# Reordering a fused state-space, attention and expert kernel: step amplitudes on VectorE, wo's gram behind the third scores, half of wo's low half on GpSimd

## What was changed

TensorE's exponent and angle products are interleaved, and its last two angle products come earlier. The products of steps and amplitudes move from GpSimd to VectorE, and VectorE's and ScalarE's lists of the state-space stage are reordered. In attention, wo's gram is issued behind the third scores instead of behind the first, with the first two value products ahead of it. Of wo's eight blocks, VectorE still makes the low part of four. For the other four, GpSimd multiplies raw by the scale in place and subtracts the high part. ScalarE makes the last high part behind the second probabilities.

```diff
@@ sp
-            sp.wait_ge(lo_o, KB)
+            sp.wait_ge(lo_o, 4)
+            sp.wait_ge(lo_pool, 4)
             sp.dma_start(raw[:, :, :], D["wf"]).then_inc(ld_f, 16)
@@ tensor
             exponents(0)
+            exponents(1)
             pe.wait_ge(stat_ready, 2)
             angles(0)
-            exponents(1)
+            exponents(2)
             angles(1)
-            for i in range(2, 9):
-                exponents(i)
+            exponents(3)
+            exponents(4)
             angles(2)
+            exponents(5)
+            exponents(6)
+            angles(3)
+            exponents(7)
+            exponents(8)
+            angles(4)
             exponents(9)
-            angles(3)
-            angles(4)
...
             turned(1)
+            angles(10)
             pe.wait_ge(xfT_ready, 1)
             total(2, 0, 3)
             kernels(2)
-            angles(10)
+            angles(11)
             kernels(3)
             turned(2)
-            angles(11)
             turned(3)
...
             maxima_scores(0)
+            v_product(0)
+            maxima_scores(1)
+            v_product(1)
+            maxima_by_head(0)
+            maxima_scores(2)
             pe.wait_ge(ld_o, 64)
             gram(3, raw[:, :, :], 0, 8, bank("gram3")[1])
-            maxima_scores(1)
+            maxima_scores(3)
             total(3, 3, 1, pj[0])
-            v_product(0)
-            maxima_by_head(0)
-            maxima_scores(2)
-            maxima_scores(3)
-            v_product(1)
+            v_product(2)
             maxima_by_head(1)
-            v_product(2)
             v_product(3)
             maxima_scores(4)
...
-                pe.wait_ge(lo_o, (4, 8)[half])
+                pe.wait_ge((lo_o, lo_pool)[half], 4)
@@ scalar
             tokens(0)
+            whole_turns(10)
             tokens(1)
+            position_sines(6)
+            step_sines(3)
             steps_copy(2)
-            whole_turns(10)
-            position_sines(6)
+            whole_turns(11)
             steps_copy(3)
-            whole_turns(11)
-            step_sines(3)
             tokens(2)
...
             def high_o(n):
                 k = slice(2 * n, 2 * n + 2)
-                if n == 0:
+                if n < 2:
                     act.wait_ge(scale_ready, 2)
-                A(wo[:, 0, k], raw[:, k, :], ACT.Copy, scale=scale[:, 3:4]).then_inc(hi_o, 1)
+                    A(wo[:, 0, k], raw[:, k, :], ACT.Copy, scale=scale[:, 3:4]).then_inc(hi_o, 1)
+                else:
+                    act.wait_ge(scaled_o, 2 * n - 2)
+                    A(wo[:, 0, k], raw[:, k, :], ACT.Copy).then_inc(hi_o, 1)
...
-            for n in range(KB // 2):
-                high_o(n)
             v_copy(0)
+            high_o(0)
+            high_o(1)
+            high_o(2)
             v_copy(2)
             act.wait_ge(fac_ready, 1)
             probabilities(0)
             probabilities(1)
+            high_o(3)
             inverses(0)
@@ gpsimd
-            def step_amplitudes(gr):
-                pool.wait_ge(g_sin, gr + 1)
-                gp.tensor_tensor(fr[:, gr % 2], fr[:, gr % 2], ampG[:, gr, :].unsqueeze(1).broadcast_to([P, 2, 512]), ALU.mult).then_inc(g_amp, 1)
...
             position_amplitudes(1)
-            step_amplitudes(1)
             position_amplitudes(2)
             position_amplitudes(3)
             position_amplitudes(4)
-            step_amplitudes(2)
             position_amplitudes(5)
             position_amplitudes(6)
-            step_amplitudes(3)
             position_amplitudes(7)
...
+            def scaled(k):
+                if k == 4:
+                    pool.wait_ge(scale_ready, 2)
+                gp.tensor_scalar(raw[:, k, :], raw[:, k, :], scale[:, 3:4], None, ALU.mult).then_inc(scaled_o, 1)
+            def low_o(k):
+                pool.wait_ge(hi_o, k // 2 + 1)
+                gp.tensor_tensor(wo[:, 1, k], raw[:, k, :], wo[:, 0, k], ALU.subtract).then_inc(lo_pool, 1)
...
-            for n in range(4):
+            for k in range(4, KB):
+                scaled(k)
+            for k in range(4, 6):
+                low_o(k)
+            attention_lo(0)
+            for k in range(6, KB):
+                low_o(k)
+            for n in range(1, 4):
                 attention_lo(n)
@@ vector
+            def step_amplitudes(gr):
+                dve.wait_ge(g_sin, gr + 1)
+                v.tensor_tensor(fr[:, gr % 2], fr[:, gr % 2], ampG[:, gr, :].unsqueeze(1).broadcast_to([P, 2, 512]), ALU.mult).then_inc(g_amp, 1)
-            for i in range(EARLY - 1):
+            for i in range(EARLY):
                 fractions(i)
...
-            fractions(EARLY - 1)
...
             channels(0)
             fractions(5)
+            step_amplitudes(1)
             fractions(6)
+            channels(1)
             square_sums(slice(0, 2), 1)
-            channels(1)
+            fractions(7)
             square_sums(slice(2, 3), 2)
-            fractions(7)
             fractions(8)
+            step_amplitudes(2)
+            channels(2)
+            fractions(9)
+            fractions(10)
             scales(1, slice(0, 3), WBITS)
-            fractions(9)
-            channels(2)
-            fractions(10)
             token_sums(0)
+            step_amplitudes(3)
             fractions(11)
+            channels(3)
             token_sums(1)
-            channels(3)
...
             queries_of_texts(1)
+            maxima(1)
+            queries_of_texts(2)
+            maxima(2)
+            maxima_split(0)
             square_sums(slice(3, 4), 3)
-            maxima(1)
             scales(2, slice(3, 4), WBITS, pj[0])
...
-            queries_of_texts(2)
-            maxima_split(0)
-            low_o(0)
-            maxima(2)
-            low_o(1)
             maxima(3)
             queries_of_texts(3)
+            maxima_split(1)
+            low_o(0)
+            maxima(4)
+            low_o(1)
             low_o(2)
-            low_o(3)
-            maxima_split(1)
-            low_o(4)
-            low_o(5)
-            maxima(4)
-            low_o(6)
             maxima(5)
             maxima_split(2)
-            low_o(7)
+            low_o(3)
             maxima(6)
```

More of the change, by code:

```diff
@@ L50 @@
     ("mean0 qk4a qk1a qk3a gram3 O0 O2 first", 1), ("mean1 qk4b qk1b qk3b v23 R0 maxT3 O4", 0),
-    ("var0 qk0a qk2a v01 maxT1 O1 O3 O5", 2), ("var1 qk0b qk2b maxT0 maxT2 R1 R3 R5", 3))]
+    ("var0 qk0a qk2a v01 O1 O3 O5", 2), ("var1 qk0b qk2b maxT0 maxT1 maxT2 R1 R3 R5", 3))]
 LATE = " ".join(f"mean{b + 2} gate{b} var{b + 2} logitT{b} routT{b} in{b}0 in{b}1 in{b}2 os{b}0 os{b}1 os{b}2" for b in range(CH)).split()
@@ L196, in fusion_kernel @@
             sem(n) for n in ("gram_full", "diag_ready", "tot_full", "scale_ready", "fac_ready"))
-        hi_kv, lo_k, lo_v, hi_q, lo_q, hi_o, lo_o, sign_done = (
-            sem(n) for n in ("hi_kv", "lo_k", "lo_v", "hi_q", "lo_q", "hi_o", "lo_o", "sign_done"))
+        hi_kv, lo_k, lo_v, hi_q, lo_q, scaled_o, hi_o, lo_o, lo_pool, sign_done = (
+            sem(n) for n in ("hi_kv", "lo_k", "lo_v", "hi_q", "lo_q", "scaled_o", "hi_o", "lo_o", "lo_pool", "sign_done"))
         set_up, init = sem("set_up"), sem("init")
```

## The program it belongs to

```python
def tok(log_dt, C, B, inv_A_real, A_imag, L):     # C is the input x
    dt = exp(log_dt); A = -exp(inv_A_real) + 1j * A_imag
    dtA = A * dt[:, None]
    Cc = B * C * (exp(dtA) - 1.0) / A
    V = exp(dtA[:, :, None] * arange(L))
    return 2.0 * einsum('chn,hnl->chl', Cc, V).real
h = concatenate([tok(...), txt], axis=1)           # 128 + 32 tokens, 1024 wide
h = h + attention(layernorm(h), Wq, Wk, Wv, Wo)    # causal, rotary, 32 heads on 8 kv heads
h = h + ffn(layernorm(h), ...)                     # xf * in_scale @ sign(W).T * out_scale + bias
```

## Baseline

| | us |
|---|---|
| time, median of 3 runs (range) | 263.33 (262.27 to 263.54) |
| time of the profiled execution | 264.2 |
| its span, slowest of 8 cores | 262.2 |
| busy PE / DVE / ACT / POOL | 198.1 / 185.9 / 115.4 / 79.8 |

### One profiled run, no edit

The page is one execution under the profiler, slowest core; times in us unless marked ns, Lnnn a source line. Parts: engine busy times, 40 slices in busy tenths (PEclk is TensorE's granted clock), DMA queues, the critical chain, the costliest instruction groups (busy, mean ns, idle before and its releaser), DMA issues.

```text
span 262.2 us, 5475 instructions; the slowest of 8 cores (255.9 to 262.2 us)
## 1 busy us (share of the span) xinstructions
PE 198.1 (76%) x2310; PEld 143.4 (55%) x2310; DVE 185.9 (71%) x304; ACT 115.4 (44%) x149; POOL 79.8 (30%) x94
## 2 busy tenths in 40 slices
PE   0199865466483349999939689996997999798795
PEld 0021752344471126777729568453366988686594
DVE  3972999938978998662152797797155886887974
ACT  1268745257953493111110840765765851151410
POOL 0588393475503000774430000011140611030100
PEclk9999997759865558999977979999799999999999
DMA  6999800000000000295992000000971000000022
GB/s 127 322 221 310 287 4 2 0 2 0 4 5 0 0 0 2 74 302 111 237 219 78 3 3 2 0 4 2 347 297 30 2 0 2 4 0 25 28 79 75
DMA packets 13374, 21.04 MB, mean 80 GB/s; under 512 B 3595, under 2 KB 12430, under 8 KB 12558
## 3 DMA queue, kind: packets, MB, share of 16 engines
q1 hardware_dynamic: 13350, 20.70, 27.6%
HBM read 16.88 MB, written 1.31 MB: 69 GB/s over the span
## 4 chain that ended last, share of the span: by engine, by line
PE 42%; DVE 29%; issue 9%; ACT 8%; DMA 5%; POOL 4%; SPq 3%; DVEq 0%; POOLq 0%; ACTq 0%
DMA raw<-in_wo 3%; SPq L330 3%; PE psum L428 3%; DVE prod L1355 2%; PE psum L456 2%; PE psum L408 2%; PE psum L779 2%; PE psum L778 2%; PE psum L535 2%; PE psum L723 2%; PE psum L536 2%; PE psum L537 2%; PE psum L725 2%; PE psum L724 2%; DVE g L1270 2%
## 5 line engine op out<-in xcount | busy, mean ns | idle before, releaser
L535 PE MATMUL psum<-x,wqk 128*128 128x320 f16 x80 | 25.1, 314 | 7.5 <-DVE x L1387 7.5
L536 PE MATMUL psum<-x,wqk 128*128 128x320 f16 x80 | 25.1, 313 | 0.0
L537 PE MATMUL psum<-x,wqk 128*128 128x320 f16 x80 | 25.0, 312 | 0.0
L723 PE MATMUL psum<-x,wo 128*128 128x160 f16 x104 | 21.8, 233 | 1.5 <-DVE h L1574 1.5
L725 PE MATMUL psum<-x,wo 128*128 128x160 f16 x104 | 21.8, 233 | 0.0
L724 PE MATMUL psum<-x,wo 128*128 128x160 f16 x104 | 21.8, 233 | 0.0
L1156 POOL TENSOR_TENSOR x<-att,x 128x512 f16<-128x512 f32 (+1 forms) x4 | 4.1, 1035 | 52.4 <-ACT x L1001 52.4
L778 PE MATMUL psum<-x,wqk 128*128 128x160 f16 x128 | 18.4, 233 | 0.0
L1147 POOL TENSOR_TENSOR att<-prod 128x320 f32<-128x320 f32 x5 | 8.4, 1679 | 32.8 <-DVE prod L1414 32.8
L779 PE MATMUL psum<-x,wqk 128*128 128x160 f16 x128 | 18.4, 233 | 0.0
L968 ACT ACTIVATE rt<-att 128x640 f16<-128x640 f32 x5 | 3.7, 737 | 32.1 <-POOL att L1148 28.1
(11 more groups left out here) (265 smaller groups left out, 611.0 us busy)
## 6 DMA issues: line engine op xcount, KB each, us to landing
raw<-in_wq SPq DMA_DIRECT2D x1, 4096.0 KB, 18.5
raw<-in_wo SPq DMA_DIRECT2D x4, 1024.0 KB, 8.2
raw<-in_wf SPq DMA_DIRECT2D x1, 4096.0 KB, 15.6
qs<-rt SPq DMA_DIRECT2D x24, 80.0 KB, 4.7
out<-h SPq DMA_DIRECT2D x8, 160.0 KB, 1.9
rawkv<-in_wk SPq DMA_DIRECT2D x1, 1024.0 KB, 9.0
rawkv<-in_wv SPq DMA_DIRECT2D x1, 1024.0 KB, 11.3
grid<-in_grid SPq DMA_DIRECT2D x1, 840.0 KB
```

The costliest lines, as they stand in the source:

```text
L535: mm(out, w_hi(k), x[:, 0, k, :], start=(k == 0), stop=False)
L536: mm(out, w_hi(k), x[:, 1, k, :], start=False, stop=False)
L537: last = mm(out, w_lo(k), x[:, 0, k, :], start=False, stop=(k == KB - 1))
L723: mm(ps[:, 0:TB], wo[:, 0, k, c], x[:, 0, k, :], start=(k == 0), stop=False)
```

## Timing with the edit

The kernel now needs 3.5% less time.

| | before | after |
|---|---|---|
| time, median, us | 263.13 | 253.77 |
| ratio (95% interval) | | 0.9645 (0.9592 to 0.9698) |
| time of the profiled execution, us | 264.2 | 254.04 |
| span of its slowest core (core 2 in both), us | 262.2 | 252.1 |
| busy PE / DVE / ACT / POOL, us | 198.1 / 185.9 / 115.4 / 79.8 | 190.9 / 188.5 / 114.8 / 94.3 |

The change gains 9.4 us.

The account below looks back on a forecast made before the run. The prediction took chains of waits through engines idle for an order of issue, not one full engine, as the bound. State space 4 plus attention 4.5 less 1 made 7.5 us off 263.3: 256.0 us, range 250.5 to 261.0.

Parts of the forecast that it names:

- both terms: The forecast's two stretches: the state-space stage, 4 us gained, and attention, 4.5 us gained with 1 us back.
- Attention, predicted 4.5 less 1: Attention: filling TensorE's waits and earlier maxima gain 4.5 us of up to 6.8; GpSimd's passes and ScalarE's order cost 1.
- The scale of wo, predicted some 3 us later: Attention: the scale of wo, and with it both of wo's halves, comes some 3 us later.
- GpSimd's half, predicted to cost 1 us on balance: Attention: eight GpSimd passes, 19 us in idle time, slow VectorE; with ScalarE's last high half before the inverses, 1 us back.
- State space, predicted 4: State-space stage: 2.5 us from interleaved angles plus 1.5 us from moved step amplitudes, fewer hand-overs and earlier third channels.
- the 2.5 us counted for the interleaved angles: State space: fractions end some 3 to 4 us sooner, but ScalarE's sines stand behind ten exponentials, so 2.5 us.
- the further 1.5 us from the rest of the reordering: State space: VectorE gets 3.7 us more work, but three hand-overs go and third channels can start sooner: 1.5 us gained.
- The way to lose that the prediction named: Attention: GpSimd's 19 us of passes block VectorE, hold up low halves, and projections start late: 265 us; slower 0.06.
- The load of wf: After attention's reordering: the load of wf starts later, with slack before its sign is needed; no size given.

## Review

### Why the prediction was right on the total and wrong on its parts

The prediction forecast a gain of 7.5 us, to 256.0 us in a range of 250.5 to 261.0; measured were 9.4 us, to 253.77. Direction and range held, but both terms were mis-sized, in opposite ways: attention gave 4.5 us more than forecast, state space 1.5 less, and together they gave 1.1 less than their sum. That the total came so near is partly luck.

**The main cause: wo's gram no longer stands in front of a load that has not landed.** The gram is 64 matmuls of wo's weights, from which the scale of wo is taken. With only the gram put back behind the first scores, the changed kernel took 263.59 us, as long as the kernel before (ratio to it 1.0016, 0.9985 to 1.0047). In the trace that is a wait of 6.28 us for the load, 1.45 us of a slower gram and 1.65 us of a longer wait for VectorE, whose new list is a cost with the old place. The attention edits alone gave 8.0 us of 263.4, the state-space edits alone 2.5. The load is not all that the gram waited for: matmuls of other operands put in front of it waited 1.95 us for the PSUM bank that the gram writes, so some 2 of the 4.5 us of wait in the kernel before would have been there with the load landed. The new place fills both.

**Attention, predicted 4.5 less 1, measured 8.0: the step that failed is that waits were summed and not what follows them.** The prediction counted the wait for the load (4.5 us) and one for maxima (2.3 us). Behind both, TensorE ran slower. The gram's 64 matmuls took 6.26 us at a mean granted clock of 0.58, and 3.83 us in the changed kernel at 1.00; the second value product took 4.4 us at 0.64, and 2.8 us at 1.00. The ledger of the stretch from the first maxima scores to the first scores of attention, 32.9 us before and 22.1 after: waits 4.5, 2.3 and 0.7 gone, 2.4 and 1.7 back from the clock, 1.1 of new waits; 10.5 of the 10.8. So the clock is some 4 us of the ledger. A run with 56 filler matmuls in the wait of the kernel before shows the clock by itself, though its time stayed at 0.9983 (0.9958 to 1.0007). On six cores the filler ran slow instead of the gram, and from the first maxima scores to the first probabilities they took 33.35 us; on one core the clock stayed at 1.00 behind the same waits, and it took 30.06 us. The Trainium skill, in "TensorE: Matmul & The Clock Gate", section "HAM oscillation — how this bites in real kernels", describes a kernel whose waits for DMA put TensorE back to its lower clock, so that the work behind each wait starts slow; the 0.58 behind the 4.5 us wait agrees.

**The scale of wo, predicted some 3 us later, came 1.8 us earlier** (143.2 against 145.0 us): the gram started 0.6 us later but was 2.4 us shorter. Counted from the first maxima, which start 2.6 us earlier, it is 0.7 us later.

**GpSimd's half, predicted to cost 1 us on balance, is worth 3.5 against the one other placement that was run.** The size of its work was right: 19 us forecast, 20.0 measured, in idle time. The step that failed is the balance. The prediction booked what GpSimd slows, and left out the four low blocks of 1.2 to 1.3 us that VectorE is rid of. With all eight blocks made on VectorE, four of them behind the third and fourth split of maxima, the kernel took 257.31 us instead of 253.77, as TensorE then waited 2.8 us for maxima and 3.1 us for probabilities. What was forecast to come back is there: ScalarE's last high half puts 1.9 us ahead of the first inverses, one VectorE operation behind GpSimd takes 1.41 us instead of 0.69, and the lead falls from 12.1 us at the first probabilities to 10.2 at the first residual. What the prediction did not count there is the clock again. Between these two marks seven cores of the kernel before took 36.8 us, at a granted clock of 1.00. In the changed kernel a wait for probabilities there has grown from 0.9 to 1.6 us. The one core that stayed at 1.00 behind it took 38.1 us, 1.3 more than before; the seven others, whose clock fell to the lower level, took 39.0 to 40.4 us.

**State space, predicted 4, measured 2.5 alone (1.5 to 3.5).** The early part gave more than the 2.5 us counted for the interleaved angles: the first channels start 5.6 us sooner, since VectorE's fractions run without a gap and the first position product no longer waits for GpSimd (1.22 us, before 3.03; GpSimd's two products there now take 6.74 us). ScalarE's sines, for which the prediction took part of it off, hold nothing up: VectorE goes from the fractions to these products after 0.22 us. The step that failed is the further 1.5 us from the rest of the reordering: behind the first channels 3.6 of the 5.6 us are lost. No run has the angles without the rest, so this split is read from the trace. From the first channels to the normalisation VectorE is busy 39.8 of 43.4 us, against 32.8 of 39.4 before; 3.7 of these 7 us are the three amplitudes. The others are longer overlaps with GpSimd: the second product of the first channels, 3.38 us after, and one integer operation, 2.10 us after, are 3.9 us longer together, and the rest is a little shorter. VectorE's timeline before had them at

```profile
39.80 1.21 DVE L1271 TENSOR_TENSOR gt<-x,xfT 128x1024 f32<-128x1024 f32 x1
...
57.35 0.34 DVE L1297 TENSOR_SCALAR tot<-tot 128x3 int32<-128x3 int32 x1
```

and after, with the second products of the other channels:

```profile
43.28 3.36 DVE L1291 TENSOR_TENSOR gt<-x,xfT 128x1024 f32<-128x1024 f32 x1
...
53.25 1.22 DVE L1291 TENSOR_TENSOR gt<-x,xfT 128x1024 f32<-128x1024 f32 x1
...
58.85 2.10 DVE L1317 TENSOR_SCALAR tot<-tot 128x3 int32<-128x3 int32 x1
...
65.80 3.38 DVE L1291 TENSOR_TENSOR gt<-x,xfT 128x1024 f32<-128x1024 f32 x1
```

The same product takes 1.22 us alone and 3.38 us beside a GpSimd product. The prediction had the third channels start sooner, as the GpSimd products that they collide with run earlier. They do start sooner (52.10 us, before 59.30), but they waited for no GpSimd product in either kernel; the other three pairs of channels waited for one before and still do, as VectorE runs earlier too. The Trainium skill, in "SBUF — State Buffer", section "Who interferes with whom", says that a VectorE instruction with two SBUF inputs contends with a GpSimd instruction that reads SBUF, and that the later one waits out the whole of the other; the stretched products agree, as the one at 65.80 us ends 1.1 us behind the GpSimd product that started at 65.60. Moving the amplitudes is not to blame: with the three products back on GpSimd the kernel took 254.65 us, no faster.

Part of the early lead also goes to order on TensorE, as its waits in the state-space stage show, before and then after:

```profile
PE psum L446 <- DVE sq L1289: 3.7, 1, 3.7
```

```profile
PE psum L429 <- DVE sq L1309: 5.7, 1, 5.7
```

Before, `turned` waited 3.7 us for square sums; after, the second chunk's `kernels` waits 5.7 us for them, since VectorE now makes them behind the second channels. Between the fraction of G2 and the first tokens the lead falls from 3.2 to 1.4 us (tokens at 54.95 before, 53.58 after). That this wait is the cause was argued from the trace; a kernel with the square sums further ahead was not run.

**The way to lose that the prediction named**, GpSimd's passes holding up the projections, did not come: GpSimd's last low block is done at 170.0 us, and the projections' first residual is at 192.2. The load of wf, which the prediction had later, starts sooner: at 170.3 us, before at 181.8.

### What to carry to other kernels

A wait of TensorE for a load costs more than its length: look at the granted clock of the work behind it, and put independent products in front of the load's first user. A list of another engine that was reordered for this has to move with it; the other attention edits with the gram left in its old place lost some 3 us against not touching attention (263.59 us with the state-space edits, 260.44 with those alone). An early lead is worth only what the next full or colliding engine lets through, so follow the lead along a few marks of the timeline before it is summed.

### What the hardware showed that was not expected

GpSimd's scaling pass, one input and a scalar for each partition, took 2.87 us for 128x1024 f32, longer than its subtraction of two tensors into f16 at 2.13 us.

An integer operation of VectorE on 3 columns took 2.10 us beside a GpSimd product, until that product ended, and the next one of the same size 0.17 us: a small operation behind a long one of GpSimd can pay for what is left of the other.

The same waits did not move TensorE's clock alike on every core. In the execution with filler matmuls all eight cores had waits of 1.95 and 2.25 us at the same places: six ran at the lower level behind both, one behind the second alone, and one behind neither.
